# Four stacked graph layers on one core: target blocks taken in runs of one to three, the window fields computed at spread-out units, and the edge search issued in two parts

## The chip, the core and the metric

The program runs on one core of a Trainium2 chip. The core has a matrix engine (TensorE, PE in the rows), a vector engine (VectorE, DVE), a scalar engine (ScalarE, ACT), GpSimd (POOL) and an engine that mostly issues transfers (SyncE, SP). All five run their own instruction streams and meet at semaphores. The metric is the device time of one execution in microseconds. Three runs of the kernel before gave 996.09, 995.95 and 994.1, so the median is 995.95 us.

## The reference

There are 3125 nodes with 128 features and 100000 edges, sorted by `dst`. Four layers follow each other, each as `x = layernorm(x + layer(x))`:

```python
support = x @ W0;  out0 = segment_sum(support[dst] * w[:, None], src) + b0     # rows by src, columns by dst
agg1 = segment_sum(x[src], dst) / max(deg, 1);  out1 = relu(x @ W_self.T + b_self + agg1 @ W_nei.T + b_nei)
agg2 = segment_sum(x[src], dst) / max(deg, 1);  out2 = relu(relu(agg2 @ W_l + x @ W_r + b_l) @ Wm1 + bm1) @ Wm2 + bm2
h = x @ W3 + b3;  e = exp(leaky_relu(s_src[src] + s_dst[dst]) - max)            # attention weights
out3 = elu(layernorm(segment_sum(e * h[dst], src) / rowsum + x) * gamma + beta)
```

All four layers use the same graph. The kernel therefore turns the edge list once into a dense matrix of edge counts (source by target, small whole numbers), stores that in memory, and uses it for layers 1 to 3. A second matrix, of edge weights, is used only for layer 0 and is consumed while it is built.

## The kernel before, in words

**Search.** Targets are taken two at a time ("groups"): 128 groups make a tile, and there are NT = 13 tiles. For every group the kernel needs the place of its first edge. VectorE compares thresholds with the last edge of each of the 125 rows of `dst` (`row_past`, `row_at`, L1134 and L1135). TensorE fetches, for the 128 groups of a tile, the row of `dst` in question into PSUM (two matmuls per tile, L671), and ScalarE counts with a Sign function and a running sum how many entries lie before the group (L925). VectorE turns the counts into start addresses (L1148 to L1150), and GpSimd gathers from them a window of 128 edges per group (L543). `pidx`, the number of each partition, comes by a round trip through memory (L453 and L455).

**Fields.** `batch(n)` (L1168 to L1181) computes on VectorE the fields of the edges of one or two windows, TensorE turns them over (`side(("window", ...))`, L686), and ScalarE copies them to `keys` (L935). `check(n)` (L1189) verifies a rounding. There is one batch of one window and then six batches of two.

**Counting.** A unit is 32 groups. There are 49 units, and a target block of 128 targets (25 of them, the last with 53) takes two units. For each unit VectorE makes one-hot matrices: `plain_hots` (L1254, L1256) and `weighted_hots` (L1262, L1263). There are two buffers of them, so those of unit u+1 can be made once TensorE has finished unit u-1. TensorE multiplies them in four slabs of 16 matmuls (L728, L729), and ScalarE copies each slab twice: weights into a strip (L966), counts into `c_stage` (L967), which SP stores.

**Turns and products.** The weights of finished blocks are also multiplied with `x` for layer 0. For each of the NQ = 7 groups of 500 columns (the last has 125) TensorE transposes a piece of each block's strip (a "turn", L700), ScalarE copies it into `wblk` (L944), TensorE multiplies it with `xd` (a "product", L713), and VectorE adds the product to `aggT` (L1273, the first ones a copy, L1270). Blocks are taken in pairs: twelve pairs and one block alone. The steps of a pair are spread over the slots of the next pair's units by the table `AFTER`; a slot is a slab of a unit. All engines walk this table in the same order, so a step has its fixed place in the row of each engine. What follows the last unit is written behind the loop. The last pair that is spread has only unit 48, four slots, for its 21 steps.

After counting, `degrees` and `flags` decide whether the fast path is valid (`takes` loads the flag into each engine's registers), and the layers follow: linear parts (L626), layer norm (L1084, L1071), dense sums over the counts (L643), and for the attention layer three sweeps over the nodes (L838, L1016, L1469, L1475).

## Time and profile before

| | us |
|---|---|
| median of 3 runs | 995.95 |
| the profiled execution: its own time | 993.64 |
| its span | 991.8 |
| TensorE busy | 836.5 (84%) |
| VectorE busy | 681.4 (69%) |
| ScalarE busy | 434.6 (44%) |
| GpSimd busy | 15.2 (2%) |
| mean granted TensorE clock, share of full | 0.925 |

The profiled execution is 2.3 us below the median. Its span begins with the first instruction and ends with the last, and 1.8 us of its own time lie around it. The first 34 us are the search and the fields of tile 0, the next 380 us are counting, and everything after 414 us is the layers. Busy shares are averages over these stages, which have different limits, so they must be read by stage. Matmuls overlap in the rows: the duration of one is longer than the distance to the next, and the distance is what counts.

### The profile page before, as it was taken

What the parts mean: (1) busy time and instruction counts of PE and PEld (TensorE: products, weight loads), DVE (VectorE), ACT (ScalarE), POOL (GpSimd) and SP (SyncE); (2) the same over time, 40 slices, a digit from 0 to 9 for tenths busy, and PEclk for the clock granted to TensorE, in tenths of its full rate; (3) what the DMA queues carried; (4) which work ended last, traced back from release to release, by engine and by line L of the source; (5) the groups of instructions that cost most, each with busy time, mean ns of one, the idle gap of its engine ahead of it and who ended that gap; (6) DMA issues with size and microseconds to landing.
All of it is one profiled execution on the core that took longest, in us unless ns stands there. A gap on an engine that the chain in (4) does not pass through costs nothing.

```text
span 991.8 us, 18685 instructions
## 1 busy us (share of the span) xinstructions
PE 836.5 (84%) x7375; PEld 603.3 (61%) x7375; DVE 681.4 (69%) x1219; ACT 434.6 (44%) x832; POOL 15.2 (2%) x19
## 2 busy tenths in 40 slices
PE   4478889999999999979987999979899999999050
PEld 0366667777777776444444444448799788788030
DVE  4999989888888885470036002272899799799992
ACT  5365667777777776230013001121644444443151
POOL 2300000000000000000000000000000000000000
PEclk9579999999999999989998999986999999999655
DMA  3210111111310000404330520000111211211002
GB/s 115 83 47 18 48 31 48 52 54 36 90 61 34 35 35 18 150 1 139 143 134 10 187 85 25 0 1 1 31 53 42 54 48 33 59 48 26 2 0 65
DMA packets 34769, 53.11 MB, mean 54 GB/s; under 512 B 6015, under 2 KB 23199, under 8 KB 34566
## 3 DMA queue, kind: packets, MB, share of 16 engines
q1 hardware_dynamic: 33734, 49.51, 15.5%
q0 software_dynamic: 832, 2.56, 0.9%
q8 instruction: 52, 0.85, 0.4%
q14 instruction: 23, 0.19, 0.1%
q10 hardware_dynamic: 128, 0.00, 0.0%
HBM read 40.20 MB, written 11.85 MB: 52 GB/s over the span
## 4 chain that ended last, share of the span: by engine, by line
issue 45%; PE 35%; DVE 15%; ACT 2%; DMA 1%; DVEq 0%; ACTq 0%; POOL 0%; POOLq 0%
PE acc L713 13%; PE acc L643 7%; PE acc L728 6%; PE acc L700 5%; PE acc L729 3%; DVE arena L1256 2%; DVE arena L1262 2%; DVE arena L1263 2%; DVE arena L1254 1%; DVE stats L1084 1%; PE acc L626 1%; DVE aggT L1273 1%; DVE x L1497 1%; DMA dst_i<-in_dst 1%; DVE mv L1071 1%
## 5 line engine op out<-in xcount | busy, mean ns | idle before, releaser
L838 PE MATMUL acc<-arena 128*125 (+2 forms) x1250 | 162.4, 280 | 12.6 <-DVE arena L1469 10.2
L728 PE MATMUL acc<-arena 128*128 128x100 f16 x1568 | 149.7, 213 | 24.6 <-DVE arena L1263 24.6
L838 PEld LDWEIGHTS acc<-arena 128*125 128x125 f32 (+1 forms) x1250 | 145.0, 187 | 26.3 <-issue 18.7
L728 PEld LDWEIGHTS acc<-arena 128*128 128x128 f16 x1568 | 131.4, 102 | 43.3 <-DVE arena L1263 29.6
L713 PE MATMUL acc<-arena 128*128 128x500 f32 (+3 forms) x350 | 153.0, 559 | 0.2 <-ACT arena L944 0.2
L729 PE MATMUL acc<-arena 128*128 128x50 f16 x1568 | 145.3, 192 | 0.0
L1016 ACT ACTIVATE arena<-aggT,col 128x1000 f32<-128x1000 f32 (+3 forms) x75 | 93.9, 1257 | 97.6 <-DVE arena L1469 97.6
L729 PEld LDWEIGHTS acc<-arena 128*128 128x128 f16 x1568 | 127.4, 99 | 15.3 <-issue 14.1
L643 PE MATMUL acc<-arena 125*128 125x512 fp8e4 (+1 forms) x700 | 132.3, 352 | 0.0
L1469 DVE SCALAR_TENSOR_TENSOR arena<-arena,col,acc 128x750 f32<-128x750 f32 (+3 forms) x100 | 102.4, 1024 | 23.7 <-ACT arena L1016 21.1
L1256 DVE TENSOR_TENSOR arena<-arena 128x4096 f16<-128x4096 f16 x49 | 112.0, 2285 | 0.0
L944 ACT COPY arena<-acc 128x500 f32<-128x500 f32 (+3 forms) x175 | 93.4, 554 | 35.1 <-PE acc L700 35.1
L643 PEld LDWEIGHTS acc<-arena 125*128 125x128 f16 x700 | 61.4, 97 | 70.9
L967 ACT ACTIVATE arena<-acc 128x400 fp8e4<-128x400 f32 x196 | 102.7, 524 | 0.0
L1475 DVE SCALAR_TENSOR_TENSOR yT<-acc,col,yT 128x750 f32<-128x750 f32 (+3 forms) x100 | 102.7, 1027 | 0.0
L1273 DVE TENSOR_TENSOR aggT<-aggT,acc 128x500 f32<-128x500 f32 (+1 forms) x84 | 51.8, 619 | 55.1 <-PE acc L713 54.4
L1341 DVE SCALAR_TENSOR_TENSOR aggT<-acc,normT 128x512 f32<-128x512 f32 (+1 forms) x14 | 8.7, 624 | 115.8 <-PE acc L643 115.8
L713 PEld LDWEIGHTS acc<-arena 128*128 128x128 f32 (+1 forms) x350 | 57.9, 191 | 35.4 <-issue 34.3
L966 ACT ACTIVATE hidden<-acc 125x400 f32<-125x400 f32 x96 | 50.9, 530 | 37.6 <-PE acc L729 36.9
L816 PE MATMUL acc<-ident,arena 125*128 125x125 f16 x625 | 50.3, 218 | 2.2 <-DVE tmp L1447 2.2
L1254 DVE TENSOR_TENSOR arena<-arena 128x1600 f16<-128x1600 f16 x49 | 48.3, 985 | 1.8 <-ACT arena L935 1.5
L1262 DVE TENSOR_TENSOR arena<-arena 128x1600 f16<-128x1600 f16 x49 | 48.3, 986 | 0.0
(223 smaller groups left out, 914.0 us busy)
## 6 DMA issues: line engine op xcount, KB each, us to landing
arena<-counts SPq DMA_DIRECT2D x12, 1600.0 KB, 6.8
counts<-arena SPq DMA_DIRECT2D x25, 400.0 KB, 2.5
arena<-counts SPq DMA_DIRECT2D x50, 128.0 KB, 2.1
arena<-counts SPq DMA_DIRECT2D x25, 144.0 KB, 2.2
x<-in_x SPq DMA_DIRECT2D x5, 312.5 KB
normT<-inverse_degrees SPq DMA_DIRECT2D x1, 1562.5 KB, 6.4
out_x<-x SPq DMA_DIRECT2D x1, 1562.5 KB
arena<-counts SPq DMA_DIRECT2D x2, 400.0 KB, 3.0
```

The source lines that it names most:

```text
L643: last = nc.tensor.matmul(acc[:, n % 2, 0:cw], x16[part][:, h, :], rhs, start=(h == 0 and part == 0), stop=(h == H - 1 and part == 1))
L713: last = nc.tensor.matmul(acc[:, product_bank(p, k), 0:cw], xd[0:depth(b), b, :], wblk[k % 2][i][0:depth(b), 0:cw], start=(i == 0), stop=( ...
L728: nc.tensor.matmul(to, lo[:, pr, :, c], key[:, pr, 0:2 * KW, c], start=True, stop=False)
L729: last = nc.tensor.matmul(to[:, KW:2 * KW], lo[:, pr, :, c], key[:, pr, 2 * KW:3 * KW, c], start=False, stop=True)
L838: last = nc.tensor.matmul(acc[0:P, a, o * (D + 1):(o + 1) * (D + 1)], e3[ph % 2][0:m, c:c + P], hN[0:m, bass.ds(b, 1), 0:D + 1].rearrange( ...
L944: ins = nc.scalar.copy(wblk[k % 2][a % 2][0:m, 0:cw], acc[0:m, bank, 0:cw])
L967: nc.scalar.activation(into(c_stage[b % 2].bitcast(F8)), columns(128, 0), ACT.Copy, scale=CS, saturate=False).then_inc(slab_out, 1)
L1016: nc.scalar.activation(relu3[ph % 2][0:m, 0:nblk * P], urow[0:m, first * P:(first + nblk) * P], ACT.Relu, bias=nkj[0:m, bass.ds(b, 1)], sc ...
L1256: nc.vector.tensor_tensor(lo, iota_lo.unsqueeze(1).broadcast_to([128, UP, LW, 2]), spread(u, 0, LW), ALU.is_equal)
L1262: nc.vector.tensor_tensor(key[:, :, KW:2 * KW, :], key[:, :, 0:KW, :], spread(u, 2, KW), ALU.mult)
L1469: nc.vector.scalar_tensor_tensor(out=by_bank(e3[par][0:m, lanes]), in0=by_bank(relu3[par][0:m, lanes]), scalar=kj[0:m, bass.ds(b, 1)], in1 ...
L1475: nc.vector.scalar_tensor_tensor(out=r, in0=of, scalar=sp_[0:m, bass.ds(b, 1)], in1=r, op0=ALU.min, op1=ALU.max).then_inc(piece_max[k], 1)
```

## The change

It has several parts.

- **Runs.** Blocks are taken in ten runs of 1, 2, 3, 3, 3, 3, 3, 3, 2 and 2 blocks (`RUNS`) instead of pairs. A product sums over all blocks of its run, so there are 70 products and additions instead of 91, with the same number of matmuls (two for each block and group of columns) and of turns. `wblk` and the strips get a third buffer each; the third strips are `x` and `xT`. The steps of a run are spread over the units of the next run. The last run, of two blocks, comes behind the loop.
- **Batches.** The six batches of two windows are at units 1, 9, 17, 25, 33 and 41 instead of 0, 2, 4, 6, 8 and 10, and TensorE turns their windows after the last slab of that unit.
- **Search.** The thresholds are compared in two parts, tiles 0 to 3 first. ScalarE calls Sign once before it has data. PSUM of the search has two buffers instead of three. The window of tile 0 is turned after tile 9 on TensorE and after tile 8 on ScalarE, and its fields and the hots of unit 0 are made before the start addresses of tiles 7 to 12. GpSimd writes `pidx` with an iota instead of the round trip through memory.
- **Transfers.** `dst` is loaded as 112 and 13 rows in two transfers. `x` is loaded at block 21 in two transfers instead of in five parts early, `src` and `w` after the last counts. The degrees are sent out at block 23, made at unit 46. The transposes of `x` ("xturn") are at units 46 to 48 instead of 17 to 23.
- **Flags.** `flags()` is computed after the last addition instead of at unit 17.

```diff
-        wblk = [[tile([DB, QW]) for _ in range(2)] for _ in range(2)]
+        wblk = [[tile([DB, QW]) for _ in range(3)] for _ in range(2)]
...
-        EARLY = 5
-        win_all = [both_halves[:, 0:EARLY * WW], normT[:, 0:(NT - EARLY) * WW]]
+        EARLY, RING = 3, 8
...
-        PAIRS = NB // 2
-
-        def units_of(p):
-            return range(4 * p, min(UNITS, 4 * p + 4))
-
...
+        RUNS = [1, 2, 3, 3, 3, 3, 3, 3, 2, 2]
+        assert sum(RUNS) == NB
+        BLOCKS_OF = [list(range(sum(RUNS[:g]), sum(RUNS[:g + 1]))) for g in range(len(RUNS))]
...
+        LAST_RUN = len(RUNS) - 1
+
+        def units_of(g):
+            return range(UB * BLOCKS_OF[g][0], min(UNITS, UB * (BLOCKS_OF[g][-1] + 1)))
...
+        def run_steps(g):
+
             steps = []
             for k in range(NQ):
-                steps += [("turn", 2 * p + i, k) for i in range(m)]
+                steps += [("turn", b, k) for b in BLOCKS_OF[g]]
                 if k:
-                    steps.append(("product", p, k - 1))
-            return steps + [("product", p, NQ - 1)]
+                    steps.append(("product", g, k - 1))
+            return steps + [("product", g, NQ - 1)]
...
-        for t0, t1 in BATCHES[1:]:
-            for t in range(t0, t1):
-                AFTER[t0 - 1, 2].append(("window", t, 0))
+
+
+        BATCH_AT = {UT // 4: 1}
+        for n in range(2, len(BATCHES)):
+            BATCH_AT[UT * BATCHES[n][0] - UT // 2 - 1] = n
+        for u, n in BATCH_AT.items():
+            for t in range(*BATCHES[n]):
+                AFTER[u, SLABS - 1].append(("window", t, 0))
         for k in range(NQ):
-            AFTER[NT + 4 + k, 1].append(("xturn", k, 0))
-        AFTER[NT + 2, 0].append(("flag", 0, 0))
-        for p in range(PAIRS):
-            slots = [(u, s) for u in units_of(p + 1) for s in range(SLABS)]
-            steps = pair_steps(p)
+            AFTER[UNITS - 3 + k // 3, k % 3].append(("xturn", k, 0))
+        DEGREES_AT, FLAGS_AT = UNITS - UT // 2 - 1, UNITS - 1
+        AFTER[DEGREES_AT + 1, 0].append(("flag", 0, 0))
+        assert max(BATCH_AT) < DEGREES_AT
+        for g in range(LAST_RUN):
+            slots = [(u, s) for u in units_of(g + 1) for s in range(SLABS)]
+            steps = run_steps(g)
             for n, step in enumerate(steps):
                 AFTER[slots[n * len(slots) // len(steps)]].append(step)
+        SEARCHED = (0, 4, NT)
+        TURN_AFTER = 8
...
-            sp.dma_start(dst_i[:], dst.rearrange("(p c) -> p c", p=P)).then_inc(dst_loaded, 16)
-            sp.wait_ge(row_ready, 1)
-            sp.dma_start(index_dram.rearrange("(a n) -> a n", a=1), iota32[0:1, :]).then_inc(index_stored, 16)
-            sp.wait_ge(index_stored, 16)
-            sp.dma_start(pidx[:, 0:1], index_dram.rearrange("(p k) -> p k", k=1)).then_inc(index_loaded, 16)
+            for p0, p1 in ((0, 112), (112, P)):
+                sp.dma_start(dst_i[p0:p1, :], dst.rearrange("(p c) -> p c", p=P)[p0:p1, :]).then_inc(dst_loaded, 16)
...
-                if b % 2 == 0 and b // 2 < XPARTS:
-                    h = slice(b // 2 * H // XPARTS, (b // 2 + 1) * H // XPARTS)
-                    sp.dma_start(x[:, h, :], x_in.rearrange("(h p) d -> p h d", p=P)[:, h, :]).then_inc(x_loaded, 16)
-                if b == 2 * XPARTS:
-                    sp.dma_start(src_i[:], src.rearrange("(p c) -> p c", p=P)).then_inc(edges_loaded, 16)
-                    sp.dma_start(w_e[:], edge_weight.rearrange("(p c) -> p c", p=P)).then_inc(edges_loaded, 16)
+                if b == BLOCKS_OF[XSTRIP + 2][0]:
+                    sp.wait_ge(side_mm, SIDE["turn", BLOCKS_OF[XSTRIP][-1], NQ - 1] + 1)
+                    for p0, p1 in ((0, 112), (112, P)):
+                        sp.dma_start(x[p0:p1, :, :], x_in.rearrange("(h p) d -> p h d", p=P)[p0:p1, :, :]).then_inc(x_loaded, 16)
...
+            sp.dma_start(src_i, src.rearrange("(p c) -> p c", p=P)).then_inc(edges_loaded, 16)
+            sp.dma_start(w_e, edge_weight.rearrange("(p c) -> p c", p=P)).then_inc(edges_loaded, 16)
...
         def _(pool):
+            nc.gpsimd.iota(pidx[:, 0:1], [[0, 1]], base=0, channel_multiplier=1,
+                           allow_small_or_imprecise_dtypes=True).then_inc(index_ready, 1)
             for t in range(NT):
                 pool.wait_ge(starts_ready, t + 1 if t < EARLY else NT)
+                wait(pool, win_ready, t - RING + 1 if t >= EARLY + RING else 0)
...
-            pe.wait_ge(search_ready, 1)
-            for t in range(NT):
-                nc.tensor.matmul(acc[:, 6, t:t + 1], row_past[:, t * TG:(t + 1) * TG], rows16[:], start=True, stop=True)
-            for t in range(NT):
-                wait(pe, counted, t - 2)
-                at_ = row_at[:, t * TG:(t + 1) * TG]
-                for k in range(2):
-                    last = nc.tensor.matmul(acc[:, 2 * (t % 3) + k, 0:EC // 2], at_, plane[:, k * (EC // 2):(k + 1) * (EC // 2)],
-                                            start=True, stop=True)
-                last.then_inc(found, 1)
-            pe.wait_ge(counted, NT)
-            pe.wait_ge(starts_ready, NT)
...
+            for t in range(NT):
+                if t in SEARCHED:
+                    n = SEARCHED.index(t)
+                    pe.wait_ge(search_ready, n + 1)
+                    for k in range(t, SEARCHED[n + 1]):
+                        nc.tensor.matmul(acc[:, 6 + n, k:k + 1], row_past[:, k * TG:(k + 1) * TG], rows16[:], start=True, stop=True)
+                wait(pe, counted, t - 1)
+                at_ = row_at[:, t * TG:(t + 1) * TG]
+                for k in range(2):
+                    last = nc.tensor.matmul(acc[:, 2 * (t % 2) + k, 0:EC // 2], at_, plane[:, k * (EC // 2):(k + 1) * (EC // 2)],
+                                            start=True, stop=True)
+                last.then_inc(found, 1)
+                if t == TURN_AFTER + 1:
+                    pe.wait_ge(ident_ready, 1)
+                    side(("window", 0, 0))
+            pe.wait_ge(counted, NT)
...
-            pe.wait_ge(ident_ready, 1)
-            side(("window", 0, 0))
...
-            act.wait_ge(columns_ready, 1)
-            for t in range(NT):
-                act.wait_ge(found, t + 1)
-                wait(act, counted, t - 1)
-                nc.scalar.activation(unread[t % 2].rearrange("p (a c) -> p a c", a=2), acc[:, 2 * (t % 3):2 * (t % 3) + 2, 0:EC // 2],
-                                     ACT.Sign, scale=-1.0, bias=cols[:, 1, t:t + 1],
-                                     accum_out=cols[:, 2, t:t + 1]).then_inc(counted, 1)
...
-            side(("window", 0, 0))
+            act.wait_ge(sign_table, 1)
+            nc.scalar.activation(small[:, 63:64], eps[:], ACT.Sign)
+            act.wait_ge(columns_ready, 1)
+            for t in range(NT):
+                act.wait_ge(found, t + 1)
+                wait(act, counted, t - 1)
+                nc.scalar.activation(unread[t % 2].rearrange("p (a c) -> p a c", a=2), acc[:, 2 * (t % 2):2 * (t % 2) + 2, 0:EC // 2],
+                                     ACT.Sign, scale=-1.0, bias=cols[:, 1, t:t + 1],
+                                     accum_out=cols[:, 2, t:t + 1]).then_inc(counted, 1)
+                if t == TURN_AFTER:
+                    side(("window", 0, 0))
...
-            dve.wait_ge(dst_loaded, 16)
+            dve.wait_ge(dst_loaded, 32)
             nc.vector.tensor_scalar(plane, dst_i[:], -float(MID), None, ALU.add)
             nc.vector.tensor_scalar(edge_f[:, 0:1], dst_i[:, EC - 1:EC], -float(MID), None, ALU.add)
             dve.wait_ge(prev_loaded, 16)
             link(nc.vector.tensor_scalar(edge_f[:, 1:2], prev_i[:], -float(MID), None, ALU.add))
-            link(nc.vector.tensor_scalar(row_past, thr_row[0:P, :], edge_f[:, 0:1], None, ALU.is_gt))
-            nc.vector.scalar_tensor_tensor(out=row_at, in0=thr_row[0:P, :], scalar=edge_f[:, 1:2], in1=row_past,
-                                           op0=ALU.is_gt, op1=ALU.subtract).then_inc(search_ready, 1)
-            dve.wait_ge(index_loaded, 16)
+            def thresholds(n):
+                c = slice(SEARCHED[n] * TG, SEARCHED[n + 1] * TG)
+                link(nc.vector.tensor_scalar(row_past[:, c], thr_row[0:P, c], edge_f[:, 0:1], None, ALU.is_gt))
...
+                nc.vector.scalar_tensor_tensor(out=row_at[:, c], in0=thr_row[0:P, c], scalar=edge_f[:, 1:2], in1=row_past[:, c],
+                                               op0=ALU.is_gt, op1=ALU.subtract).then_inc(search_ready, 1)
+
+            thresholds(0)
+            dve.wait_ge(index_ready, 1)
             link(nc.vector.tensor_scalar(pidx[:, 1:2], pidx[:, 0:1], 2.0, None, ALU.mult))
             EVEN, BIAS, SIGNS, ODD, SUMS = (cols[:, k, 0:NT] for k in range(5))
             link(nc.vector.tensor_scalar(EVEN, thr_row.rearrange("p (t g) -> p t g", g=TG)[:, :, 0], pidx[:, 1:2], None, ALU.add))
             nc.vector.tensor_scalar(BIAS, EVEN, -0.5, None, ALU.add).then_inc(columns_ready, 1)
+            thresholds(1)
...
-            for t0, t1 in ((0, 1), (1, 2), (2, 4), (4, 7), (7, 10), (10, NT)):
+
+            def starts(t0, t1):
                 dve.wait_ge(counted, t1)
-                link(nc.vector.tensor_tensor(SUMS[:, t0:t1], SIGNS[:, t0:t1], acc[:, 6, t0:t1], ALU.add))
+                link(nc.vector.tensor_tensor(SUMS[:, t0:t1], SIGNS[:, t0:t1], acc[:, 6 + (t0 >= SEARCHED[1]), t0:t1], ALU.add))
...
+            for t0, t1 in ((0, 1), (1, 2), (2, 4)):
+                starts(t0, t1)
             batch(0)
+            starts(4, 7)
             plain_hots(0)
             weighted_hots(0)
             check(0)
+            for t0, t1 in ((7, 10), (10, NT)):
+                starts(t0, t1)
             for u in range(UNITS):
                 if u:
-                    adds(u - 1, (2, 3))
-                n = u // 2 + 1
-                if u % 2 == 0 and n < len(BATCHES):
-                    batch(n)
-                if u == NT:
+                    adds(u - 1, range(SLABS // 2, SLABS))
+                if u in BATCH_AT:
+                    batch(BATCH_AT[u])
+                if u == DEGREES_AT:
                     degrees()
-                if u == NT + 4:
-                    flags()
                 if u + 1 < UNITS:
                     plain_hots(u + 1)
-                adds(u, (0, 1))
+                adds(u, range(SLABS // 2))
                 if u + 1 < UNITS:
                     weighted_hots(u + 1)
-                if u % 2 == 0 and n < len(BATCHES):
-                    check(n)
-            adds(UNITS - 1, (2, 3))
-            for step in pair_steps(PAIRS):
+                if u in BATCH_AT:
+                    check(BATCH_AT[u])
+            adds(UNITS - 1, range(SLABS // 2, SLABS))
+            for step in run_steps(LAST_RUN):
                 if step[0] == "product":
                     add_product(*step[1:])
+            flags()
             fast0 = takes(dve, FAST0)
             with branch(fast0, FAST0, False):
                 dve.wait_ge(node_iota_ready["layer0"], 1)
```

Three places show how instructions move. The first is VectorE in the search. In the kernel before, the addresses of tiles 10 to 12 (`cols`, `start_i`) stand ahead of the first fields (L1168 on, of the windows in `hidden`):

```order
L1148 TENSOR_TENSOR cols<-cols,acc 128x3
L1149 TENSOR_SCALAR cols<-cols 128x3
L1150 TENSOR_SCALAR start_i<-cols 128x3
L1168 TENSOR_SCALAR arena<-hidden 128x128
L1170 TENSOR_SCALAR tmp2,held<-hidden,cols 128x128
L1172 TENSOR_SCALAR arena<-arena 128x128
L1174 SCALAR_TENSOR_TENSOR tmp2,held<-hidden,cols,tmp2 128x128
```

In the changed kernel, from the last row of those fields on (L1178 to L1180 are addresses, L1284 to L1293 the hots of unit 0):

```order
L1211 CAST arena<-src_words 128x128
L1178 TENSOR_TENSOR cols<-cols,acc 128x3
L1179 TENSOR_SCALAR cols<-cols 128x3
L1180 TENSOR_SCALAR start_i<-cols 128x3
L1284 TENSOR_TENSOR arena<-arena 128x16x100
L1286 TENSOR_TENSOR arena<-arena 128x4096
L1292 TENSOR_TENSOR arena<-arena 128x16x100
L1293 TENSOR_TENSOR arena<-arena 128x16x100
L1219 SCALAR_TENSOR_TENSOR tmp2,held<-src_words,arena 128x128
L1178 TENSOR_TENSOR cols<-cols,acc 128x3
L1179 TENSOR_SCALAR cols<-cols 128x3
L1180 TENSOR_SCALAR start_i<-cols 128x3
```

The fields moved ahead of three groups of addresses, the hots of unit 0 ahead of two.

The second place is a batch amid full counting, at unit 17 of the changed kernel, on VectorE (L1303 is the addition of a product; L1198 to L1211 are the batch):

```order
L1293 TENSOR_TENSOR arena<-arena 128x16x100
L1303 TENSOR_TENSOR aggT<-aggT,acc 128x500
L1198 TENSOR_SCALAR src_words<-normT 128x256
L1200 TENSOR_SCALAR tmp,held<-normT,cols 128x128 x2
L1202 TENSOR_SCALAR src_words<-src_words 128x256
L1204 SCALAR_TENSOR_TENSOR tmp,held<-normT,cols,tmp 128x128 x2
L1206 SCALAR_TENSOR_TENSOR w_words<-src_words,normT 128x2x128
L1207 SCALAR_TENSOR_TENSOR src_words<-src_words,tmp 128x256
L1208 TENSOR_SCALAR w_words<-normT 128x2x128
L1209 SCALAR_TENSOR_TENSOR w_words<-src_words,tmp 128x2x128
L1210 SCALAR_TENSOR_TENSOR src_words<-normT,w_words 128x256
L1211 CAST w_words<-src_words 128x2x128
```

In the kernel before no batch stands here; its last one is at unit 10.

The third place is the end of counting on ScalarE. Before (L966 and L967 are the copies of a slab, L944 those of a turn), from the last slab on:

```order
L966 ACTIVATE x<-acc 125x25x16
L967 ACTIVATE arena<-acc 128x25x16
L944 COPY arena<-acc 128x125 x2
L944 COPY arena<-acc 53x500 x6
L944 COPY arena<-acc 53x125
L354 TENSOR_LOAD flag_i
```

After:

```order
L991 ACTIVATE hidden<-acc 125x25x16
L992 ACTIVATE arena<-acc 128x25x16
L957 COPY arena<-acc 128x500
L957 COPY arena<-acc 53x500
L957 COPY arena<-acc 128x500
L957 COPY arena<-acc 53x500
L957 COPY arena<-acc 128x500
```

Behind the last slab stand the turns of two blocks, 128 and 53 deep, in alternation, instead of the last turns of a pair and those of one block.

## Rows read from the trace of the kernel before

**Rows 1.** Windows: stretch and its length, busy us of each engine, clock, transfers

```profile
1.90:5.10 3.20, 0.00 (x0) 0.00 (x0) 2.42 (x13) 0.00 (x0) 0.00 (x0) 1.00 0.29 101
34.00:64.00 30.00, 19.47 (x272) 17.76 (x272) 29.21 (x59) 16.06 (x36) 3.06 (x3) 0.50 0.13 40
128.00:133.00 5.00, 5.00 (x47) 3.16 (x44) 4.98 (x5) 1.81 (x5) 0.00 (x0) 0.66 0.02 3
281.00:308.12 27.12, 26.61 (x335) 20.21 (x334) 23.87 (x23) 19.80 (x46) 0.00 (x0) 1.00 0.10 32
384.00:413.70 29.70, 28.15 (x171) 16.64 (x167) 8.48 (x14) 14.79 (x31) 0.00 (x0) 1.00 0.37 139
```

**Rows 2.** Waits of TensorE, 36 to 136.4 us: total, times, longest

```profile
PE acc L728 <- DVE arena L1263: 14.8, 8, 3.0
```

**Rows 3.** The same view from 136.4 to 384 us

```profile
PE acc L728 <- DVE arena L1263: 4.1, 9, 0.5
```

**Rows 4.** Timeline of the search: start, us, engine, line, [idle before, releaser]

```profile
6.29 0.58 DVE L1130 TENSOR_SCALAR normT<-dst_i 125x800 f16<-125x800 int32 x1 [1.66 <-DMA dst_i<-in_dst]
...
7.02 0.65 DVE L1134 TENSOR_SCALAR normT<-normT,edge_f 125x1664 f16<-125x1664 f16 x1
7.71 1.95 DVE L1135 SCALAR_TENSOR_TENSOR normT<-normT,edge_f 125x1664 f16<-125x1664 f16 x1
...
9.72 0.51 PE L666 MATMUL acc<-rows,normT 125*128 125x1 f16 x13 [9.72 <-DVE normT L1135]
...
11.01 1.28 ACT L925 ACT_TABLE_LOAD   x1 [11.01 <-PE acc L671]
12.30 0.93 ACT L925 ACTIVATE hidden<-acc,cols 128x800 f16<-128x800 f32 x1
...
14.20 1.30 POOL L543 DMA_INDIRECT hidden<-in_edges,start_i  x1 [13.76 <-DVE start_i L1150]
...
17.62 0.88 SPq L458 DMA_DIRECT2D arena<-in_x  x1
...
24.80 0.24 DVE L1168 TENSOR_SCALAR arena<-hidden 128x128 f32<-128x128 int32 x1
...
29.14 0.99 DVE L1254 TENSOR_TENSOR arena<-arena 128x1600 f16<-128x1600 f16 x1 [1.46 <-ACT arena L935]
```

**Rows 5.** Timeline of VectorE: the last hots of units 0, 1 and 12

```profile
33.16 0.99 DVE L1263 TENSOR_TENSOR arena<-arena 128x1600 f16<-128x1600 f16 x1
...
43.08 0.98 DVE L1263 TENSOR_TENSOR arena<-arena 128x1600 f16<-128x1600 f16 x1
...
132.65 0.98 DVE L1263 TENSOR_TENSOR arena<-arena 128x1600 f16<-128x1600 f16 x1
```

**Rows 6.** Timeline of TensorE in full counting: a turn, a slab, a product

```profile
309.28 0.63 PE L700 MATMUL acc<-ident,yT 125*128 125x125 f32 x4
309.74 0.21 PE L728 MATMUL acc<-arena 128*128 128x100 f16 x1
...
310.34 1.92 PE L713 MATMUL acc<-arena 128*128 128x500 f32 x4
312.10 0.21 PE L728 MATMUL acc<-arena 128*128 128x100 f16 x1
```

**Rows 7.** Groups by line, 281 to 308.12 us: the additions

```profile
L1273 DVE TENSOR_TENSOR aggT<-aggT,acc 128x500 f32<-128x500 f32 (+1 forms) x7 | 4.3, 618 | 3.3 <-PE acc L713 3.2
```

**Rows 8.** Timeline of the end of counting

```profile
402.81 1.02 PE L700 MATMUL acc<-ident,x 125*53 125x125 f32 x8
...
414.22 0.15 DVE L1242 COPY tmp<-ones 128x1 f32<-128x1 f32 x1 [0.49 <-DVE aggT L1273]
...
414.43 1.84 PE L626 MATMUL acc<-aggT,W 128*128 128x500 f32 x3 [1.39 <-DVE tmp L1242]
```

**Rows 9.** Timeline at 504 us, where a flag is used at once

```profile
503.85 0.15 DVE L1360 CAST flag_i<-small 128x1 int32<-128x1 f32 x1
...
505.21 1.08 PE L626 MATMUL acc<-xT,WS 128*128 128x500 f32 x2 [2.63 <-DVE tmp L1242]
```

100 lines of the change are left out of this document (53 added, 47 removed).

## The prediction

> **What bounds the kernel now.** I read the windows by stage first, then the waits of TensorE, then the timelines of the places that the change touches. From 281 to 308.12 us [rows 1], one period of four units and two blocks, TensorE is busy for 26.61 of 27.12 us and VectorE for 23.87: TensorE is the bound, and it hardly ever waits for hots (4.1 us in 248 us, never over 0.5 [rows 3]). From 36 to 136.4 us it is the other way: TensorE waits 14.8 us for hots, up to 3.0 at once [rows 2], because all six double batches stand in units 0 to 10. From 34 to 64 us VectorE works 29.21 of 30 us, and TensorE has half its clock [rows 1]. At the end, from 384 us, VectorE is nearly idle and TensorE works through steps without units. So there are three quantities: when the first hots are ready, how much VectorE must do up to unit 12, and what TensorE has left from there.
>
> **Units of account.** On TensorE the distance between starts counts [rows 6]: a turn is 309.74 - 309.28 = 0.46, a slab 310.34 - 309.74 = 0.60, a product of two blocks 312.10 - 310.34 = 1.76. A period holds 16 slabs (9.6), and for two blocks six full and one quarter-sized group of turns and product, 16.8; that is 26.4, and 0.7 are waits. So a block costs about 8.5. On VectorE the hots of a unit take 34.15 - 29.14 = 5.0 [rows 4, 5]. From the hots of unit 0 to those of unit 1, 34.15 to 44.06, are 9.9 [rows 5], so batch and check cost 4.9. An addition costs 4.3 / 7 = 0.61 [rows 7].
>
> **The start.** The first compare begins at 6.29, having waited 1.66 for `dst` [rows 4]. Two transfers of 112 and 13 rows may end that wait or leave it: gain 0 to 1.66. I take 1.0, since the compare also needs the last edges, whose transfer is not changed. From 1.90 to 5.10 us, while `dst` comes in, the transfer engines are busy for a share of 0.29 [rows 1], 4.6 of 16. The Trainium skill ("DMA: Bandwidth & Descriptors", "Why a DMA increments its semaphore by 16 and not by 1") says that a transfer uses the largest number of engines up to 16 that divides its rows, so 5 for 125 rows, 16 for 112 and 13 for 13. By that rule the whole 1.66 would be gained, 0.7 more than I take.
>
> - Compare: 5.3 + 0.73 (from L1130 to L1134), then four thirteenths of 0.69 + 1.95, with 0.1 for the second start: TensorE begins at 6.9 instead of 9.72 [rows 4].
> - Fetching took 11.01 - 9.72 = 1.3; nine of thirteen small matmuls (0.35) go behind it. The table load (1.28) is out of the way. The first Sign runs at 7.9 instead of 12.30.
> - The first address is not 4.4 earlier, because VectorE now has other work in front of it: the rest of the compare (1.8) and eight small instructions of about 0.16, to 10.0, then 0.9 for the address and GpSimd. The gather starts at 10.9 instead of 14.20.
> - It lands as before, 17.62 - 14.20 = 3.4 later, at 14.3. The fields no longer wait for the addresses up to 24.80. From the fields to the first hots are 29.14 - 24.80 = 4.3, then 5.0 of hots: ready at 23.6 instead of 34.15, 10.5 earlier.
> - ScalarE has done its nine Signs by then (7.9 + 9 x 0.93 = 16.3; two PSUM buffers may cost it 1.5, still hidden). The trace has no iota of GpSimd. It is first in its row and is needed only at 6.9, so it is 0 to 3 us late, taken as 0.
>
> **Up to unit 12.** The check and two groups of addresses take 1.5, so the hots of unit 1 are ready at 23.6 + 1.5 + 5.0 = 30.1, those of unit 2 after a batch at 40.0. Then come ten more units (50.0), one batch (4.9; the next is at unit 17), 14 additions (8.6) and a second small check: 103.8. Here the cover is thin: at half clock TensorE needs 2 x (2.4 + 8.5 / 4) = 9.1 for each of units 2 to 5 against 6.1 of VectorE. TensorE is busy without a break from unit 2, so I charge one such unit, 3.0; nothing and all four (12) are the ends. The hots of unit 12 are ready at 107 instead of 133.6, 27 earlier.
>
> **From unit 12 to the end of counting.** At that point three blocks are done instead of four, and four batches are still to come, so much of the 27 goes back.
>
> - Units 12 to 41 carry 15 blocks: 7.5 x 27.12 = 203.4.
> - Units 42 to 45 carry three blocks instead of two: 27.12 + 8.5 = 35.6.
> - Units 46 to 48 carry two: 0.75 x 27.12 + 0.5 x 8.5 = 24.6, and seven transposes of `x` at 0.46: 27.8. ScalarE has about 24 us of copies there, so 0 to 2 more, taken as 0, as TensorE is above it.
> - Behind the loop two blocks. The last pair before took 402.81 - 384.0 = 18.8 [rows 1, 8], and the last addition 0.9: 19.7.
>
> Together 286.5, to 393.5. The same way of counting gives for the kernel before 133.6 + 9 x 27.12 + 2.4 + 3.2 + 18.8 + 10.9 = 413.0, against 413.7.
>
> Now the batches at 17, 25, 33 and 41. Per unit VectorE needs 5.0 + 7/6 x 0.61 = 5.7 against 6.8 of TensorE, and with a batch in eight units 6.3: on average it fits. But it can be only one unit ahead. It begins the batch about 1 us before TensorE begins unit u, and the next hots are ready at -1.0 + 4.3 + 5.7 = 9.0 instead of 6.8; the check behind them delays the following ones too. I take 3.0 for each, 12.0; the ends are 0 (average) and 4.9 (all of it, as in the units before 12). The additions stand behind the batch, and products wait for them, but TensorE is stopped then anyway. The turning of the windows lies in this pause.
>
> The clock: at 128 to 133 us the granted clock is 0.66 of full [rows 1], a share that 1.7 us of loss explains (5.00 x 0.34). This lies in the stretch of the eight waits for hots of up to 3.0 us [rows 2], so a fall can follow such a wait, and need not. I charge one fall for the four batches, 1.7. The Trainium skill ("TensorE: Matmul & The Clock Gate", "Why this matters for your kernels") warns of idle gaps between bursts of matmuls as the cause of such falls. By that rule every batch could bring one, 5.1 more; that is part of the slower rival below.
>
> Products: 21 fewer, each with about 0.08 of its 1.76 beyond four matmuls of 0.42: -1.5. Counting ends at 393.5 + 12.0 + 1.7 - 1.5 = 405.7 instead of 413.7.
>
> **Behind counting.** The flag is now computed on the path: three small instructions, 0.55. Where a flag is used at once, TensorE starts 505.21 - 504.00 = 1.2 after it [rows 9]; at the end of counting it starts 414.43 - 413.73 = 0.7 after the last addition [rows 8]. So 0.5 more, together +1.0. The loads of `src` and `w` and the later count loads are hidden by the linear part and layer norm, 0 to 2, taken as 0. The layers are unchanged, but their clock falls may shift: -2 to +2.
>
> **Sum.** -8.0 + 1.0 = -7.0, from 993.64 to 986.6 for the profiled execution. That lay 2.3 below the median, so on the median 989.0.
>
> **Rivals.**
>
> - *The batches sink in.* If VectorE reaches each batch earlier (fewer additions leave it idle before it), each costs 1 instead of 3 and no clock falls: -9.7, 979 us. For it: the average of 6.3 against 6.8. Against it: only two buffers of hots, and a wait of 3.0 us where batches stood before [rows 2].
> - *The batches break the period (slower).* In units 17, 25, 33 and 41 TensorE has a full load, where before half of the batches fell on light units. If a batch costs its full 4.9 and the clock falls after each (1.7), the four cost 26.4 instead of 13.7: 1001.7 us. It decides from 5.7 a batch. For it: from the hots of unit 1 to those of unit 12, 133.63 - 44.06 = 89.6 us [rows 5], VectorE set the pace with 11 x 5.0 + 5 x 4.9 + 14 x 0.61 = 88.0, so each batch then cost all its time. Against it: there VectorE had a batch every two units and no unit in which to catch up.
> - *The head start is smaller.* The compare gains nothing from the two transfers, the iota is late by a microsecond, or half clock lasts over two units: 5 us later, 994 us, no change that can be measured. For it: half clock until 64 us before [rows 1]. Against it: units 2 to 5 now give TensorE uninterrupted work.
>
> **Chances and range.** Forecast (984.5 to 993) 0.50, batches sink in 0.17, slower 0.18, smaller head start 0.15. About 0.2%, 2 us, can be told from no change. Faster: 0.49 + 0.17 + 0.04 = 0.70; same 0.12; slower 0.18. The start (+-2), the batches (-8 to +8), half clock (-3 to +9) and the later clock (+-2) give a range of 980 to 1000.
>
> **What would show it.** The gather near 10.9 and the first hots near 23.6; the hots of unit 12 near 107; waits of TensorE for hots of 2 to 3.5 us at units 17, 25, 33 and 41 and none elsewhere after unit 12; 27 us for four units with two blocks; the last addition near 406, then the linear part 1.7 us behind it. Hots of unit 12 after 113, or batch waits above 5, would make the prediction wrong.

## The result and the profile after

| | before | after |
|---|---|---|
| median, us | 995.95 | 989.83 (5 runs, 988.37 to 990.45) |
| ratio to before, 95% interval | | 0.9935 [0.9921, 0.9949] |
| the profiled execution: own time, us | 993.64 | 989.83 |
| its span | 991.8 | 988.0 |
| TensorE busy | 836.5 (84%) | 842.3 (85%) |
| VectorE busy | 681.4 (69%) | 669.7 (68%) |
| first hots ready | 34.15 | 25.23 |
| hots of unit 12 ready | 133.6 | 106.9 |
| last addition over | 413.7 | 409.1 |
| linear part begins | 414.43 | 411.19 |
| from there to the end of the span | 577.4 | 576.8 |

The kernel is 6.1 us faster by medians and 3.8 us by the two profiled executions, because that of before lies 2.3 us under its median. The forecast was 989.0. Of the 3.8 us between the profiled executions, 3.2 are made before the linear part (414.43 to 411.19); the layers take 0.6 less.

The windows of the changed kernel (from:to, length, busy us of each engine with instructions, granted clock, transfers) answer to [rows 1]:

```profile
25.50:110.00 84.50, 68.93 (x952) 56.72 (x951) 80.24 (x110) 54.70 (x127) 13.98 (x10) 0.92 0.17 54
110.00:300.00 190.00, 182.73 (x2253) 137.80 (x2251) 164.87 (x199) 133.15 (x316) 0.00 (x0) 0.98 0.11 35
380.00:407.00 27.00, 26.17 (x164) 14.43 (x163) 5.68 (x9) 12.68 (x29) 0.00 (x0) 1.00 0.39 120
```

Up to 110 us VectorE still has no room (80.24 of 84.50), but the granted clock of this stretch is now 0.92, where over the same 84.5 us it was 0.77 before. From 110 us TensorE is the bound, and its clock is 0.98, not 1.00: two falls to half clock lie there, and what they are worth is taken up below.

The timeline of the start (start, us, engine, line, [idle before, releaser]) answers to [rows 4]:

```profile
4.48 0.57 DVE L1154 TENSOR_SCALAR normT<-dst_i 125x800 f16<-125x800 int32 x1
...
6.41 0.27 PE L712 MATMUL acc<-rows,normT 125*128 125x1 f16 x4 [6.41 <-DVE normT L1161]
...
8.23 0.14 POOL L554 IOTA pidx<- 128x1 f32 x1 [7.79 <-issue]
8.40 0.15 DVE L1166 TENSOR_SCALAR pidx<-pidx 128x1 f32<-128x1 f32 x1 [2.05 <-POOL pidx L554]
...
9.07 0.93 ACT L966 ACTIVATE hidden<-acc,cols 128x800 f16<-128x800 f32 x1 [6.22 <-DVE cols L1169]
...
12.34 1.30 POOL L560 DMA_INDIRECT hidden<-in_edges,start_i  x1 [3.97 <-DVE start_i L1180]
...
15.72 0.47 DVE L1198 TENSOR_SCALAR src_words<-hidden 128x128 f32<-128x128 int32 x1 [1.83 <-DMA hidden<-in_edges,start_i]
```

`dst` no longer stops anybody: the first compare begins at 4.48. But the iota, GpSimd's first instruction behind four constant fills that are done by 0.44, runs only at 8.23, and VectorE stands still for 2.05 us in front of the index. The gather starts at 12.34.

Waits of TensorE from 110 to 345 us (total, times, longest) answer to [rows 3]. Below them, the wait behind the batch of unit 17 is shown first on VectorE, then on TensorE, with a window around it:

```profile
PE acc L748 <- DVE arena L1293: 7.7, 7, 2.6
```

```profile
145.45 0.99 DVE L1284 TENSOR_TENSOR arena<-arena 128x1600 f16<-128x1600 f16 x1
146.36 2.28 DVE L1286 TENSOR_TENSOR arena<-arena 128x4096 f16<-128x4096 f16 x1
148.56 0.98 DVE L1292 TENSOR_TENSOR arena<-arena 128x1600 f16<-128x1600 f16 x1
149.47 0.98 DVE L1293 TENSOR_TENSOR arena<-arena 128x1600 f16<-128x1600 f16 x1
...
147.06 0.88 PE L735 MATMUL acc<-arena 128*128 128x125 f32 x6
...
150.51 0.27 PE L748 MATMUL acc<-arena 128*128 128x100 f16 x1 [2.56 <-DVE arena L1293]
...
149.50:153.50 4.00, 2.99 (x31) 2.94 (x32) 3.93 (x10) 1.44 (x4) 0.00 (x0) 0.57 0.05 15
```

VectorE finishes the batch at 145.4 and then needs its usual 5 us for the hots of unit 18. TensorE runs dry at 147.95. The slab at 150.51 is then slower than usual (0.27 us for its first matmul, against 0.21 in the rows of full counting [rows 6]): the granted clock of the four microseconds around it is 0.57.

The end of counting answers to [rows 8]:

```profile
402.88 0.68 DVE L1303 TENSOR_TENSOR aggT<-aggT,acc 128x500 f32<-128x500 f32 x1 [2.21 <-PE acc L735]
...
408.83 0.29 DVE L1303 TENSOR_TENSOR aggT<-aggT,acc 128x125 f32<-128x125 f32 x1 [0.15 <-PE acc L735]
...
409.27 0.16 DVE L1238 TENSOR_TENSOR flag_i<-small 128x1 int32<-128x1 f32 x1
...
410.99 0.15 DVE L1272 COPY tmp<-ones 128x1 f32<-128x1 f32 x1 [1.55 <-issue]
...
411.19 1.10 PE L643 MATMUL acc<-aggT,W 128*128 128x500 f32 x2 [2.40 <-DVE tmp L1272]
```

Between the flag and L1272, VectorE has 1.55 us that no wait explains ("issue"); by the program it takes the flag into its registers there and branches on it. Before, only the computing of the flag stood elsewhere, at unit 17; the flag was taken and branched on at this same place, behind the last addition, and the pause was 0.49 [rows 8].

### The profile page after: what moved, and what is told of

Read it like the earlier page. It is cut to its first block, busy times and chain, and to the rows that moved or that the text cites. A ratio compares the mean times of both kernels' runs of the same rounds, so it can differ in the third digit from the quotient of the medians.

```text
span 988.0 us, 18627 instructions
## 1 busy us (share of the span) xinstructions
PE 842.3 (85%) x7375; PEld 606.6 (61%) x7375; DVE 669.7 (68%) x1199; ACT 431.6 (44%) x833; POOL 18.3 (2%) x20
## 3 DMA queue, kind: packets, MB, share of 16 engines
q0 software_dynamic: 832, 2.56, 0.9%
## 4 chain that ended last, share of the span: by engine, by line
issue 46%; PE 33%; DVE 17%; ACT 2%; DMA 0%; DVEq 0%; POOL 0%; POOLq 0%; ACTq 0%
PE acc L735 12%; PE acc L660 7%; PE acc L704 6%; PE acc L748 5%; DVE arena L1286 3%; PE acc L749 3%; DVE arena L1292 2%; DVE arena L1293 2%; DVE arena L1284 1%; DVE stats L1109 1%; DVE x L1530 1%; PE acc L643 1%; DVE mv L1096 1%; DVE stats L1573 1%; DVE yT L1593 0%
## 5 line engine op out<-in xcount | busy, mean ns | idle before, releaser
L858 PE MATMUL acc<-arena 128*125 (+2 forms) x1250 | 161.9, 280 | 13.1 <-DVE arena L1502 10.9
L748 PE MATMUL acc<-arena 128*128 128x100 f16 x1568 | 150.4, 213 | 26.1 <-DVE arena L1293 25.2
L735 PE MATMUL acc<-arena 128*128 128x500 f32 (+3 forms) x350 | 150.2, 558 | 0.0
L749 PEld LDWEIGHTS acc<-arena 128*128 128x128 f16 x1568 | 127.6, 99 | 15.0 <-issue 13.7
L957 ACT COPY arena<-acc 128x500 f32<-128x500 f32 (+3 forms) x175 | 96.8, 567 | 25.6 <-PE acc L704 25.3
L992 ACT ACTIVATE arena<-acc 128x400 fp8e4<-128x400 f32 x196 | 106.2, 542 | 0.0
L1303 DVE TENSOR_TENSOR aggT<-aggT,acc 128x500 f32<-128x500 f32 (+1 forms) x63 | 38.8, 619 | 69.5 <-PE acc L735 68.8
L991 ACT ACTIVATE hidden<-acc 125x400 f32<-125x400 f32 x76 | 41.7, 549 | 30.7 <-PE acc L749 30.5
L991 ACT ACTIVATE x<-acc 125x400 f32<-125x400 f32 x64 | 34.6, 540 | 44.6 <-PE acc L749 44.1
L1284 DVE TENSOR_TENSOR arena<-arena 128x1600 f16<-128x1600 f16 x49 | 48.3, 986 | 2.9 <-PE acc L749 1.9
```

Of the source, the lines that this page charges most:

```text
L735: last = nc.tensor.matmul(acc[:, product_bank(p, k), 0:cw], xd[0:depth(b), b, :], wblk[k % 2][i][0:depth(b), 0:cw], start=(i == 0), stop=( ...
L748: nc.tensor.matmul(to, lo[:, pr, :, c], key[:, pr, 0:2 * KW, c], start=True, stop=False)
L749: last = nc.tensor.matmul(to[:, KW:2 * KW], lo[:, pr, :, c], key[:, pr, 2 * KW:3 * KW, c], start=False, stop=True)
L858: last = nc.tensor.matmul(acc[0:P, a, o * (D + 1):(o + 1) * (D + 1)], e3[ph % 2][0:m, c:c + P], hN[0:m, bass.ds(b, 1), 0:D + 1].rearrange( ...
L957: ins = nc.scalar.copy(wblk[k % 2][i][0:m, 0:cw], acc[0:m, bank, 0:cw])
L991: nc.scalar.activation(into(strip_of(b)), columns(P, KW), ACT.Copy, scale=1.0 / WS_)
```

## The experiments

All are edits of the changed kernel. First I took its parts back one at a time, then tested the reason for a surprise, then put together what helped. "Half clock" is the time in which the granted clock was 1.2 instead of 2.4 GHz, summed over the falls in a stretch. Half of it is work that TensorE did not do, and so the most that the falls can cost; e_flags and e_onedst below show that they can cost less. In the profiled execution, from 110 to 400 us, it was 3.4 us before and 10.2 after. The trace is one execution, and several kernels here spread over 2 to 6 us from run to run, so terms are read from traces and verdicts from medians. The cuts of code show the lines that matter, "..." stands for the rest.

### e_oldsearch: the search in the old order

```diff
-        SEARCHED = (0, 4, NT)
-        TURN_AFTER = 8
+        SEARCHED = (0, NT)
+        TURN_AFTER = 99
...
-            for t0, t1 in ((0, 1), (1, 2), (2, 4)):
+            for t0, t1 in ((0, 1), (1, 2), (2, 4), (4, 7), (7, 10), (10, NT)):
                 starts(t0, t1)
             batch(0)
...
```

> The changed kernel with the search of before as far as its order goes: thresholds in one part, the window of tile 0 turned after all thirteen tiles, its fields after all start addresses, hots of unit 0 after that. Runs, batches, iota, early Sign and split dst stay. Theory (the head start passes through whole, since VectorE sets the pace up to unit 12): first hots near 33.5 instead of 25.2, hots of unit 12 near 113.5 instead of 106.9 (8.3 later, less the 1.3 for two groups of addresses that stand ahead of unit 1 in the changed kernel), end 6 to 7 us later, 996. Rival (TensorE's later work absorbs it): end less than 3 us later.

Measured: 995.41 us, ratio 0.9991 [0.9978, 1.0004]. The timeline of VectorE at the first hots and at the check behind them:

```profile
31.02 0.98 DVE L1293 TENSOR_TENSOR arena<-arena 128x1600 f16<-128x1600 f16 x1
31.92 0.28 DVE L1219 SCALAR_TENSOR_TENSOR tmp<-src_words,arena 128x128 f16<-128x128 f32 x1
```

First hots come at 32.0 instead of 25.2, unit 12 at 112.5 instead of 106.9, the last addition at 413.3 instead of 409.1. By the traces the head start of 6.8 us is 5.6 at unit 12 and 4.2 at the last addition; the 1.5 between are given back in full counting, where this execution has no fall and that of the changed kernel has two. By the medians the head start is worth 5.6 us, 995.4 instead of 989.8; the twelve runs lie between 992.1 and 996.5, and the profiled one (992.19) is among the fastest. So most of it goes through to the end, 4 to 6 us.

### e_pairs: blocks in pairs again

```diff
-        RUNS = [1, 2, 3, 3, 3, 3, 3, 3, 2, 2]
+        RUNS = [2] * 12 + [1]
...
```

> The changed kernel with twelve pairs of blocks and one alone instead of the ten runs; x is loaded at block 21 as before. Theory (runs matter little, because TensorE's matmuls are the same): 21 more additions make VectorE 13 us busier and take about 0.4 us of slack per unit, so the four batches at full load wait about 1.5 us more each, joints of products cost 1.5: 4 to 8 us slower than the changed kernel. But units 2 to 11 see less of it, and the last run is only one block, whose end is 1 us shorter. Rival (the runs carry the whole gain): 10 us slower or more. Other rival: no difference.

Measured: 983.97 us, ratio 0.9871 [0.9849, 0.9894]. That is 5.9 us faster than the changed kernel, with the sign against what was written. TensorE's waits from 110 to 345 us, and a window, in this kernel:

```profile
PE acc L748 <- DVE arena L1293: 13.6, 12, 2.4
...
110.00:400.00 290.00, 274.21 (x3250) 203.97 (x3247) 241.53 (x307) 199.00 (x459) 0.00 (x0) 0.99 0.15 47
```

It waits more (13.6 against 7.7 us) and is faster. The reason could be a better spread of the load, the end, or the clock: half clock from 110 to 400 us is 3.4 against 10.2 us. By the traces the linear part starts at 406.05 instead of 411.19, 5.1 earlier, and the layers take 576.8 in both.

### e_crowd: the batches at units 0, 2, ..., 10 again

```diff
-        BATCH_AT = {UT // 4: 1}
-        for n in range(2, len(BATCHES)):
-            BATCH_AT[UT * BATCHES[n][0] - UT // 2 - 1] = n
+        BATCH_AT = {2 * (n - 1): n for n in range(1, len(BATCHES))}
```

> The changed kernel with the six batches at units 0, 2, 4, 6, 8 and 10 as before. Theory (a batch at full load costs only what VectorE cannot catch up, 2 us of wait and a fall of the clock, against 4.9 in the early units): hots of unit 12 near 126.5 (four batches of 4.9 earlier in the row), end 126.5 + 203.4 + 35.6 + 30 + 19.4 = 415 instead of 409, 5 to 8 us slower. Rival (spreading gains nothing, the waits only move): within 2 us.

Measured: 995.8 us, ratio 0.9998 [0.9987, 1.0009], so spreading the batches is worth 6.0 us, as expected (5 to 8). Window 26 to 110 us of this kernel:

```profile
26.00:110.00 84.00, 60.11 (x792) 47.26 (x790) 80.89 (x159) 48.23 (x108) 14.35 (x10) 0.82 0.14 46
```

Hots of unit 12 come at 127.0, 20.1 later: for four more batches, 5.0 each. From there to the hots of unit 42 this kernel has no batch and takes 201.94 us, where the changed one takes 216.23 (106.91 to 323.14). A batch at full load thus costs (216.23 - 201.94) / 4 = 3.57, the clock falls included. Of the 20.1 us, 14.3 are given back there; last addition 6.2 later.

### e_singles: twelve batches of one window

```diff
-        BATCHES = [(0, 1)] + [(t, t + TB) for t in range(1, NT, TB)]
-        EARLY, RING = 3, 8
+        BATCHES = [(t, t + 1) for t in range(NT)]
+        EARLY, RING = 2, 8
...
-        BATCH_AT = {UT // 4: 1}
-        for n in range(2, len(BATCHES)):
-            BATCH_AT[UT * BATCHES[n][0] - UT // 2 - 1] = n
+        BATCH_AT = {UT * t - 3: t for t in range(1, NT)}
...
```

> The changed kernel with twelve batches of one window at units 1, 5, 9 to 45 instead of six of two; window 2 lies in normT. A batch of one window takes 2.9 us on VectorE where one of two takes 4.4, so VectorE works about 9 us more in all. Theory (a batch costs what exceeds the one unit that VectorE may be ahead): each of nine at full load waits 0 to 1 us instead of 1 to 2.6 for four, and no clock falls after them: 2 to 5 us faster. Rival (work on VectorE is what counts): 2 to 5 us slower.

Measured: 987.09 us, ratio 0.9906 [0.9886, 0.9927], 2.7 faster than the changed kernel. Waits of TensorE from 110 to 345 us:

```profile
PE acc L746 <- DVE arena L1291: 8.9, 10, 1.2
```

The waits are more in total than the 7.7 of the changed kernel, but none is over 1.2, and the clock does not fall between 110 and 400 us. From the hots of unit 12 to those of unit 42 it takes 213.92 us where the changed kernel takes 216.23. The comparison under e_onedst below puts 1.6 of these 2.3 us on the falls and leaves 0.7 for the batches themselves; another 0.9 are gained behind unit 42, where the changed kernel has its third fall.

### e_runs2: the first run has two blocks

```diff
-        RUNS = [1, 2, 3, 3, 3, 3, 3, 3, 2, 2]
+        RUNS = [2, 2, 2, 3, 3, 3, 3, 3, 2, 2]
```

> The changed kernel with runs of 2, 2, 2, 3, 3, 3, 3, 3, 2 and 2 blocks. It forms after the pairs came out 6 us faster than the runs. Theory (what counts is how many blocks TensorE has done when its load becomes full; the first runs of 1 and 2 let it idle while VectorE sets the pace): six blocks are done by unit 18 as with the runs, but there is no full load before unit 18, so VectorE sets the pace up to it: hots of unit 18 near 144 instead of 150.5, and everything behind it as in the changed kernel: last addition near 403, 5 to 7 us faster. Rival A (the last run of two blocks, or its tail, is what costs): no faster than the changed kernel, since the end is the same. Rival B (a product over three blocks is itself slow at full load): 1 to 2 us faster at most.

Measured: 988.81 us, ratio 0.9923 [0.991, 0.9936]: 1.0 faster than the changed kernel, not 5 to 7, and with runs between 986.8 and 990.4 that is hardly clear of noise. The same view:

```profile
PE acc L748 <- DVE arena L1293: 11.8, 9, 4.9
```

The waits rise from 7.7 to 11.8 us, the longest to 4.9 (at 144.6 us, the units before are light now), and half clock stays at 10.2 us. An earlier block alone does not bring what pairs bring. The time fits rival B, but not its reason: with runs, full counting is faster and not slower than with pairs, as b_runs and b_pairs show below.

### e_index: the index by one transfer on the chip

```diff
-            nc.gpsimd.iota(pidx[:, 0:1], [[0, 1]], base=0, channel_multiplier=1,
-                           allow_small_or_imprecise_dtypes=True).then_inc(index_ready, 1)
...
+            sp.wait_ge(row_ready, 1)
+            sp.dma_start(pidx[:, 0:1], iota32[0:1, :]).then_inc(index_ready, 16)
...
```

> The changed kernel with the partition index copied by one transfer from a row to a column within the on-chip memory instead of GpSimd's iota. Theory (the iota, 8.2 us, is what VectorE waits 2.05 us for, and the head start passes through): the column is there near 5.5, VectorE waits for nothing, first hots 1.5 to 2.2 us earlier, end 1 to 2 us earlier. Rival (a transfer of 128 single words is as late as the iota): no difference; where it is later than 8.2, slower.

Measured: 986.52 us, ratio 0.9896 [0.9883, 0.991], 3.3 faster than the changed kernel. Its timeline:

```profile
3.15 0.61 SPq L472 DMA_DIRECT2D pidx<-tmp  x1
...
6.33 0.14 DVE L1168 TENSOR_SCALAR pidx<-pidx 128x1 f32<-128x1 f32 x1
...
7.53 0.93 ACT L967 ACTIVATE hidden<-acc,cols 128x800 f16<-128x800 f32 x1 [4.70 <-PE acc L717]
...
10.27 1.30 POOL L561 DMA_INDIRECT hidden<-in_edges,start_i  x1 [9.83 <-DVE start_i L1182]
```

VectorE uses the index at 6.33 without a wait; gather and first hots are 2.07 earlier (10.27, 23.16). The hots of unit 12 come 2.7 earlier, and the last addition 4.3. The other 1.6 go with one clock fall fewer (half clock 6.8 instead of 10.2 us), and that is not the index's doing: e_flags, which keeps the iota, has the same fall fewer and the same 1.6 less.

### e_flags and e_onedst: the flags at unit 48, and `dst` in one transfer

```diff
+                if u == FLAGS_AT:
+                    flags()
...
-            flags()
```

Each of these two ran once, so only their timelines are read.

> The changed kernel with the flags computed at unit 48 instead of after the last addition. Theory (the flag lies on the path now): from the end of the last addition to the linear part 0.7 us instead of 2.07. Rival (VectorE then waits for the copy of the flag sums at unit 48): a wait there, and TensorE late for hots of unit 48. A difference of 1.4 us can't be told from the time of one run; the step is read in the timeline.

Measured, e_flags: 988.69 us. The three small instructions are gone from the path, the pause is not:

```profile
407.31 0.28 DVE L1303 TENSOR_TENSOR aggT<-aggT,acc 128x125 f32<-128x125 f32 x1 [0.15 <-PE acc L735]
408.84 0.15 DVE L1272 COPY tmp<-ones 128x1 f32<-128x1 f32 x1 [1.24 <-issue]
...
409.05 2.87 PE L643 MATMUL acc<-aggT,W 128*128 128x500 f32 x3 [1.77 <-DVE tmp L1272]
```

From last addition to linear part are 1.46 us instead of 2.07; before it was 0.7. With the same line at the same unit it is 0.7 again in b_double and b_pairs, and 1.1 in b_runs. Why VectorE is late by 1.24 here and not there stays open.

```diff
-            for p0, p1 in ((0, 112), (112, P)):
-                sp.dma_start(dst_i[p0:p1, :], dst.rearrange("(p c) -> p c", p=P)[p0:p1, :]).then_inc(dst_loaded, 16)
+            sp.dma_start(dst_i[:], dst.rearrange("(p c) -> p c", p=P)).then_inc(dst_loaded, 32)
```

> The changed kernel with dst loaded in one transfer of 125 rows as before. Theory (125 rows go through 5 engines, 112 through 16): VectorE waits for dst until 6.3 instead of beginning at 4.48. But it waits for the iota until 8.4 in any case, so the first hots move by less than 0.5 us. Rival (the two transfers gave nothing, the start at 4.48 came from the missing round trip): begin at 4.5.

Measured, e_onedst: 990.07 us.

```profile
6.39 0.58 DVE L1153 TENSOR_SCALAR normT<-dst_i 125x800 f16<-125x800 int32 x1 [1.82 <-DMA dst_i<-in_dst]
...
9.78 0.14 POOL L553 IOTA pidx<- 128x1 f32 x1 [9.34 <-issue]
9.94 0.15 DVE L1165 TENSOR_SCALAR pidx<-pidx 128x1 f32<-128x1 f32 x1 [1.68 <-POOL pidx L553]
```

In one transfer `dst` comes 1.9 us later. I expected this to vanish in the wait for the iota. It does not: the iota itself moves from 8.23 to 9.78, and the first hots from 25.23 to 26.50. In the eight kernels that have the iota and two transfers it runs at 8.23 to 8.65, so the 9.78 is outside their spread. What holds it (no engine, says the trace: "issue") was not found. The 1.3 us are there at the hots of unit 12 too (108.19 against 106.91), but not at the last addition (408.79 against 409.12): in full counting this execution is 1.6 us faster than that of the changed kernel, as are those of e_flags and e_index.

Between unit 12 and unit 42 these kernels run the same instructions, so their executions show what a fall costs. Windows from the hots of unit 12 to those of unit 42, of the changed kernel, e_flags and e_onedst:

```profile
106.91:323.14 216.23, 206.21 (x2537) 155.28 (x2537) 187.01 (x232) 149.50 (x354) 0.00 (x0) 0.98 0.11 36
```

```profile
107.01:321.64 214.63, 204.79 (x2537) 154.70 (x2537) 187.06 (x232) 149.59 (x354) 0.00 (x0) 0.99 0.11 37
```

```profile
108.19:322.82 214.63, 203.44 (x2537) 153.23 (x2537) 187.02 (x232) 149.37 (x354) 0.00 (x0) 1.00 0.11 37
```

Two falls, one fall and none. The fall behind the batch of unit 25, which only the first has, costs 1.6 us, nearly all of its 1.7. The one behind the batch of unit 17, which e_flags has and e_onedst has not, costs nothing. In its place e_onedst has a wait for the hots of the next unit:

```profile
158.17 0.22 PE L747 MATMUL acc<-arena 128*128 128x100 f16 x1 [1.29 <-DVE arena L1292]
```

In e_flags no wait stands there: the slower TensorE arrives when the hots are ready. So half of the half clock is an upper bound, and whether a fall comes differs between executions with the same pauses: behind the two pauses at unit 25 (0.89 and 1.19 or 1.20) it came in the first of these three only.

### e_shift: pairs with the single block first

This tests where the pairs win. With the run of one block first, four blocks are done by unit 12, as in e_pairs, but units 46 to 48 and the part behind the loop have two blocks each, as in the changed kernel.

```diff
-        RUNS = [2] * 12 + [1]
+        RUNS = [1] + [2] * 12
...
```

> The changed kernel with runs of 1 and then twelve times 2 blocks: the load of pairs, but with the end of the changed kernel (two blocks in units 46 to 48, two behind the loop). It tells two causes of the runs' loss apart. Theory (most of it lies before unit 18: TensorE idles whenever a run is larger than the one that it is working off; by unit 12 it has done four blocks here as with pairs, three with the runs): as the pairs up to unit 42, last addition near 405.5, 0 to 2 us slower than the pairs, 4 us faster than the changed kernel. Rival (it is the end, where ScalarE has the copies of two blocks and of xT in three units, that costs): as slow as the changed kernel, 989 to 990.

Measured: 990.01 us, ratio 0.9942 [0.992, 0.9964]: as slow as the changed kernel, 6.0 slower than e_pairs. The time is the one of the rival; the stretches below tell another story. TensorE's timeline at 212 us, with the addition on VectorE that ends before it, and the window of full counting:

```profile
211.19 0.67 DVE L1303 TENSOR_TENSOR aggT<-aggT,acc 128x500 f32<-128x500 f32 x1
...
212.01 0.68 PE L735 MATMUL acc<-arena 128*128 128x125 f32 x4 [1.57 <-ACT arena L947]
213.72 0.27 PE L748 MATMUL acc<-arena 128*128 128x100 f16 x1 [1.03 <-DVE arena L1293]
...
110.00:400.00 290.00, 272.63 (x3227) 204.58 (x3224) 240.29 (x304) 199.22 (x457) 0.00 (x0) 0.98 0.15 44
```

Here every batch brings two pauses close together, 1.57 us before a product and 1.03 before the hots. The view puts the first down to ScalarE's copies of the windows (L947), which end at 211.89. By the program the product does not need them: it needs the turned blocks, copied by 208.0, and the addition of the product before last, which VectorE has behind its batch and ends at 211.86. So both pauses belong to VectorE's batch. At 212.8, 274.3 and 332.3 us, three of the four batches, the clock falls. Half clock is 13.7 us, against 3.4 in e_pairs. By stretches, against e_pairs: 1.7 later at the hots of unit 12, 2.6 more up to those of unit 42 (221.50 against 218.93, with 10.2 us of half clock and none in e_pairs), 1.9 more from there to the last addition (77.7 against 75.86). So the order of the blocks decides what stands beside a batch, and with it the pauses and falls. Half of 10.2 us would be 5.1; the whole difference of that stretch, pauses included, is 2.6. Only the last 1.9 are what the rival meant.

### b_double, b_pairs and b_runs: what helped, together

b_double is e_pairs with the index of e_index and the flags of e_flags. b_pairs has single-window batches from tile 5 on besides. b_runs is b_pairs with the runs of 1 to 3 blocks.

```diff
-        BATCHES = [(0, 1)] + [(t, t + TB) for t in range(1, NT, TB)]
+        BATCHES = [(0, 1), (1, 3), (3, 5)] + [(t, t + 1) for t in range(5, NT)]
...
+        BATCH_AT = {1: 1, 9: 2}
+        for n in range(3, len(BATCHES)):
+            BATCH_AT[UT * BATCHES[n][0] - 3] = n
```

> Pairs, the index copied by one transfer, the flags at unit 48, batches of two windows as in the changed kernel. If the parts add up: 984.0 (pairs) - 3.3 (index) - 0.6 (flags, as its timeline shows) = 980.1 us. Rival (the index gain was partly one fall of the clock less, which is chance): 981.5.

> As the kernel with pairs, index and flags, but from tile 5 on batches of one window, at units 17, 21 to 45. With pairs VectorE has 5.0 + 7/4 x 0.61 = 6.1 us per unit, and a batch of one window with its check in four units makes that 6.9, over TensorE's 6.8; with one of two in eight it is 6.7. Theory (what exceeds the one unit of lead counts, so small batches still win where the average just fits): 0 to 2 us faster than with batches of two. Rival (VectorE's sum decides at this load): 1 to 4 us slower.

> The runs of 1 to 3 blocks of the changed kernel, with everything else as in b_pairs: single-window batches from tile 5, index by one on-chip transfer, flags at unit 48. It completes a square of runs or pairs with or without half clock in full counting: changed kernel 989.8 with runs and 10.2 us of half clock from 110 to 400 us, e_singles 987.1 with runs and none, e_pairs 984.0 and b_pairs 982.5 with pairs and 3.4 and 0. Theory: of the 5.9 us that runs cost, about half are the clock falls (3.4 us of loss less than with pairs at most), and the rest, about 3, are the later full load and the end of two blocks beside the transposes of x: no clock fall between 110 and 400 us here, hots of unit 12 near 104, last addition near 403, and 985.5 us. Rival one: all 5.9 are clock falls, then it takes 982 to 983.5 like b_pairs. Rival two: the clock plays no part and the load alone costs it, then 988 to 989. Decides: below 984 the first rival, above 987 the second.

| | us | ratio to before | half clock 110 to 400 us | last addition | linear part to end |
|---|---|---|---|---|---|
| b_double | 981.88 | 0.9858 [0.9838, 0.9877] | 0.5 | 399.7 | 579.2 |
| b_pairs | 982.46 | 0.9858 [0.984, 0.9877] | 0 | 400.1 | 580.4 |
| b_runs | 981.57 | 0.9851 [0.9829, 0.9873] | 0 | 402.1 | 576.4 |

The 0.5 of b_double is the first part of a fall at 399.5, with which the other two also enter the layers; none of the three has a fall in full counting. The three can't be told apart and are the best versions: 14 us (1.4%) under before, 8 under the changed kernel. b_double was expected at 980.1 if the parts add up, and came out where the rival had it (981.5): under pairs, index and flags together bring 2.1 us by the medians and not 3.9. By the traces the parts more than add up before the linear part, which begins 5.7 earlier (400.40 against 406.05), and the layers behind it take 2.4 longer. So the rival had the time, but its reason, a fall, does not show in counting. b_pairs was expected up to 2 faster or 1 to 4 slower than b_double, and did neither; where the clock does not fall in either, shorter batches bring nothing in the sum. Between units 12 and 42 they save 2.0 us (217.00 against 218.95), with one window fewer in that stretch, but lose 0.8 before and 1.5 behind it. b_runs was expected at 985.5, and came out where the first rival had it. But its trace doesn't say that runs are free. Last additions, first of b_runs, then of b_pairs:

```profile
401.86 0.28 DVE L1305 TENSOR_TENSOR aggT<-aggT,acc 128x125 f32<-128x125 f32 x1 [0.15 <-PE acc L736]
```

```profile
399.19 0.87 DVE L1305 TENSOR_TENSOR aggT<-aggT,acc 128x500 f32<-128x500 f32 x2 [0.60 <-PE acc L736]
```

Counting ends 2.1 us later with runs even without a fall. The layers, with the same instructions, are 4.0 us shorter. Windows from the linear part to the end, first b_runs, then b_pairs:

```profile
403.22:979.60 576.38, 476.68 (x3146) 337.87 (x3146) 341.73 (x734) 163.34 (x216) 0.74 (x2) 0.91 0.17 52
```

```profile
400.76:981.20 580.44, 477.59 (x3146) 338.36 (x3146) 341.86 (x734) 163.34 (x216) 0.74 (x2) 0.91 0.17 53
```

Half of the 4.0 appears where b_pairs has one fall more (92 us into the layers), the other half in the last 86 us, where its falls lie otherwise. Among the other kernels with pairs the same stretch took 575.5 (e_shift), 576.8 (e_pairs) and 579.2 (b_double), so it does not belong to the pairs as such.

## Why the prediction was right, point by point

The likeliest case came true with its sign, and by the medians with its size; by the profiled executions 3.8 us were gained where 7.0 were forecast. The mechanism held: first hots earlier, fewer batches up to unit 12, and part of it given back at full load. Some terms did not hold, and some errors cancelled.

- **The start.** `dst`: taken 5.3, measured 4.48; the gain was not the 1.0 of the middle but 1.8. The two runs, 4.48 in two transfers and 6.39 in one, differ by 1.9. The Trainium skill ("DMA: Bandwidth & Descriptors", "Why a DMA increments its semaphore by 16 and not by 1") spreads 125 rows over 5 engines and 112 over 16; my estimate by it was a gain of the whole 1.66. The two runs agree with it better than with the value I took. The iota: taken 0, bounded 0 to 3, measured 2.05 of waiting. This is the term that was mis-sized. I had no row for such an instruction of GpSimd and chose the end that suited its place in the program. First Sign 9.07 (predicted 7.9), gather 12.34 (10.9), first hots 25.23 (23.6).
- **Up to unit 12.** Hots of unit 1 at 31.56 (30.1), of unit 2 at 41.04 (40.0), of unit 12 at 106.9 (107). The steps between took 1.1 less than counted from unit 2 on. The 3.0 for half clock can't be told apart in it. The "smaller head start" rival named the iota, and the iota was late, but it did not decide.
- **From unit 12 to the end of the loop's batches.** The sum gave 322.6 for the hots of unit 42; measured 323.14. Full counting without batches took 201.94; forecast were 203.4 less 1.5 for the products, 201.9. Each batch was to cost 3.0 and one clock fall in four 1.7, 13.7 together; measured 14.3. Two falls lie in the stretch, at 149.9 and 207.9, of which by e_flags and e_onedst only the second cost time, 1.6. The batches without falls cost (214.63 - 201.94) / 4 = 3.2 instead of 3.0. The slower rival was right that a fall would follow more than one batch, but not on what that costs, so its threshold of 5.7 was not reached (3.57 measured). What did not come as written are the waits, which were to be 2 to 3.5 at each of the four units. They were 2.56 at units 17 and 41. At unit 25 there were two, 0.89 for ScalarE's copy of the windows and 1.19 for the hots, and at unit 33 none above 0.4. The turning of the windows was to lie in the pause; at unit 17 it is 0.44 us of TensorE's own work ahead of it (146.62 to 147.06).
- **Units 42 to 48.** 36.5 for units 42 to 45 (predicted 35.6), with a third fall of 3.4 us at 324.0, behind the batch of unit 41, worth at most 1.7. And 30.0 for units 46 to 48 (27.8). There a term had the bounds 0 to 2 and was taken as 0, because TensorE is above ScalarE in the sum over the stretch. Waits of TensorE from 345 to 410 us and one of them in the timeline:

```profile
PE acc L704 <- ACT xT L950: 2.4, 4, 0.7
...
383.21 0.65 PE L704 MATMUL acc<-ident,yT 125*128 125x125 f32 x4 [0.64 <-ACT xT L950]
```

  Four times the next turn waits until ScalarE has copied the transposes of `x` out of PSUM. An average below the bound did not exclude waits at the place where the copies stand together. With one block less in these units, e_pairs has one such wait, 0.7.
- **Behind counting.** Last addition 409.1 (405.7), linear part 2.07 behind it (1.7). The 3.4 us of the former are the items above: 0.5 up to unit 42, 0.9 and 2.2 behind it, the tail 0.3 less. The layers moved by 0.6, inside the -2 to +2.
- **Sum.** -8.0 + 1.0 was forecast; -4.6 + 1.4 - 0.6 = -3.8 was measured against the same execution. That the median came out at 989.83 and not above 992 is because that of after is its profiled time, while before's profiled execution was 2.3 under its median. So the forecast of 7.0 us stands against 6.1 by the medians and 3.8 by the traces: that 989.0 was met within 0.8 was partly luck.

**What each part is worth.** By the medians the order of the search is worth 5.6 us (e_oldsearch) and spreading the batches 6.0 (e_crowd). `dst` in two transfers comes on top, 1.3 at the first hots and at unit 12; e_oldsearch keeps it. The index from GpSimd saves nothing against one on-chip transfer: it costs 2.1 at the first hots and 2.7 at unit 12, and 3.3 by the medians; the fall of the clock that its trace has fewer is missing in e_flags too, where the iota is kept. The flags on the path cost 0.6 in e_flags. The runs cost 5.9 us against pairs (e_pairs), and about cancel one of the two gains. The prediction held 21 products fewer to be worth 1.5 and had the late block, three done by unit 12 instead of four, in its sum; it never counted this block as the price of the runs.

**What the runs' 5.9 us are.** By the traces 5.1 of them lie before the linear part. Runs less pairs, in us, by stretches:

| | up to hots of unit 12 | unit 12 to 42 | unit 42 to last addition | to linear part | sum |
|---|---|---|---|---|---|
| changed kernel less e_pairs | -2.6 | -2.7 | +10.1 | +0.3 | +5.1 |
| b_runs less b_pairs (no falls) | -2.2 | -4.6 | +8.9 | +0.4 | +2.5 |

With runs one block less is done by unit 12, where VectorE is the bound, and one more is left behind unit 42, where it costs its 8.5 on TensorE. Between, both do 15 blocks, and there runs are faster: fewer products and additions, fewer or shorter waits. Without falls, the late block costs 8.5 - 2.2 = 6.3 and full counting returns 4.6. In the changed kernel two falls lie in that middle stretch, of which one cost 1.6 (e_pairs has its only one at 328.2, behind it, as the changed kernel has its third), so only 2.7 come back; e_onedst, with no fall there, would give 218.93 - 214.63 = 4.3. The 10.1 hold 1.6 beyond the block, of which the waits for ScalarE are 2.4 against 0.7. So: late block 5.9, saved by larger runs 4.3, falls 1.6, end 1.6, flag path 0.3: 5.1. The 1.6 for falls hold for these two executions; e_flags, e_index and e_onedst, with the same instructions there, have less of them, and how often the fall at unit 25 comes over many runs was not measured. Single-window batches bring 2.7 us under runs, where they take falls and a wait away, and nothing under pairs (b_double, b_pairs), where there are none to take away. That a block done early matters is shown only in this sum: e_runs2, made to show it, put its block into the early stretch and lost the gain to a wait of 4.9, since units 12 to 17 were then too light for TensorE. And b_runs, 2.5 us behind b_pairs at the linear part, is level with it at the end, because its layers took 4.0 less; why they did stays open.

## What to carry to other kernels

A pause of the bound engine can have two prices, the wait and the clock behind it. Half clock in the windows shows the second, but only as an upper bound: at unit 25 a fall of 3.4 us cost 1.6, at unit 17 it cost nothing, because TensorE would have waited there anyway. What settles it is the length of the same stretch in two executions that differ in the fall. Where falls cost time, try several short pauses instead of few long ones. Spreading VectorE's heavy steps over the loop pays even where each then meets full load, because early on they cost their full 5.0 and here 3.6. Bigger runs of matmuls save additions on an engine that is not the bound; ask first what their steps collide with at the end.

## What the runs showed of the hardware

- An iota of 0.14 us on GpSimd, with nothing to wait for and only four constant fills ahead of it, ran at 8.23 to 8.65 us in eight kernels, and at 9.78 when `dst` came in as one transfer of 125 rows. One transfer of 128 words from one row into a column, issued at 3.15, was used at 6.33, without a wait.
- Pauses of TensorE and its clock between 110 and 345 us, over the nine traces with double batches there (changed kernel, e_oldsearch, e_index, e_flags, e_onedst, e_runs2, e_pairs, e_shift, b_double): after or within single pauses of 2.56 to 2.60 it fell nine times in eleven, in one of 4.92 too, and at single ones of 2.33 to 2.35 once in eight. At two close together it fell in three of four at 1.57 and 1.03 (e_shift), and in two of six at 0.9 and 1.2 to 1.3. At the 34 waits of up to 1.2 in e_singles, b_pairs and b_runs it never fell. The Trainium skill ("TensorE: Matmul & The Clock Gate", "Why this matters for your kernels") warns of idle gaps between bursts of matmuls. These traces agree, with falls behind pauses of 2.56 to 4.92; besides, a fall can come behind two shorter pauses, and the same pause does not always bring one. A fall in counting lasted 3.4 or 6.8 us.
- The layers have the same instructions in all kernels, but their falls do not lie at the same places, and from the linear part to the end they took from 575.0 (e_oldsearch) to 580.4 us (b_pairs). A difference of 4 us between two kernels can come from there alone; what moves these falls was not tested.
